# A new order of the steps at the start of four fused transformer blocks, with a table load ahead and four more zero matmuls

### Which function is being tuned?

```python
def block(x, f, *w):
    return x + layernorm(f(layernorm(x), *w))

def attention(x, w_qkv, b_qkv, w_dense, b_dense):      # 32 query heads, 8 key heads of 16
    q, k, v = split(x @ w_qkv.T + b_qkv)
    q, k = rope(q), rope(k)
    probs = softmax(where(causal, q @ k.T / 16, min))
    return (probs @ v) @ w_dense.T + b_dense

def experts(x, base_W, gate_W, lora_A, lora_B):        # the best 2 of 28, rank 8
    gate = softmax_of_top2(x @ gate_W.T)
    return x @ base_W.T + ((x @ lora_A.T) * gate * 2) @ lora_B.T

def taylor(x, ...):                                    # 6 orders, plus a gated FFN of 1248
    up, delta = x @ up_w.T, x @ gate_w.T - local_point
    out = up @ local_approx_output.T + sum((delta**m / m! * up) @ fuse_weight[m].T for m in 1..6)
    return out + (silu(x @ ffn_gate_w.T) * (x @ ffn_up_w.T)) @ ffn_down_w.T

def swiglu(x, w12, b12, w3, b3):
    x1, x2 = split(x @ w12.T + b12)
    return (silu(x1) * x2) @ w3.T + b3

x = block(x, attention); x = block(x, experts); x = block(x, taylor); x = block(x, swiglu)
```

### What was edited?

`ORDER` is a new list. VectorE's part now begins stats.0, norm.0, xlo.0, w.0, w.0.1, stats.1, where it began stats.0, norm.0, stats.1, w.0, w.0.1, norm.1, xlo.0. On ScalarE `norm.1` stands behind both halves of weights 1 and 2 instead of ahead of them, `bias.0` behind the first weights, and `w.6` ahead of the first `exp`. TensorE has 24 `warm` instead of 20, 11 of them ahead of the first transposes instead of 15, and transposes tile 1 behind the products `q` of tile 0. The rest of the list is reordered as well, with the same steps. ScalarE also gets one activation over eight zeros ahead of all its steps, which waits for VectorE's fill of the zeros alone; the load of its function table goes ahead of that one.

```diff
 ORDER = """
-stats.0 warm.0 warm.1 bias.0 warm.2 norm.0 warm.3 stats.1 warm.4 w.0 warm.5 warm.6 warm.7 w.0.1 xhi.0 norm.1
-xlo.0 w.1 w.1.1 warm.8 warm.9 w.2 w.2.1 warm.10 ropek.0 warm.11 evac.0 warm.12 warm.13 move.0 w.3 xhi.1 w.3.1
-w.4 warm.14 bias.0.1 w.4.1 lntr.0 warm.15 rope.0 w.5 qhi.0 warm.16 kv.0 kv.0.1 kkeep.0 evac.1 warm.17 xlo.1
-qkeep.0 qlo.0 qkeep.0.1 kv.0.2 lntr.1 kv.0.3 w.5.1 ropek.1 warm.18 warm.19 q.0 qkeep.0.2 q.0.1 max.0 qkeep.0.3
-max.1 q.0.2 exp.0 q.0.3 exp.1 phi.0 q.1 rope.1 kkeep.1 max.2 ktr.0 exp.2 plo.0 phi.1 exp.3 q.1.1 kv.1 max.3
-plo.1 kv.1.1 phi.2 max.4 kv.1.2 kv.1.3 q.1.2 qtr.0 qtr.0.1 qtr.0.2 ctx.1 qtr.0.3 plo.2 exp.4 scores.0 scores.1
...
+warm.0 stats.0 norm.0 xlo.0 w.0 xhi.0 w.0.1 bias.0 warm.1 stats.1 warm.2 warm.3 move.0 w.1 warm.4 warm.5 warm.6
+w.1.1 warm.7 w.2 warm.8 w.2.1 evac.0 warm.9 bias.0.1 warm.10 lntr.0 warm.11 warm.12 norm.1 warm.13 warm.20 kv.0
+w.3 w.3.1 kv.0.1 warm.21 ropek.0 warm.22 warm.23 w.4 rope.0 xlo.1 kv.0.2 warm.14 warm.15 kv.0.3 xhi.1 qlo.0
+w.4.1 w.5 qhi.0 warm.16 q.0 ropek.1 q.0.1 kkeep.0 max.0 evac.1 max.1 max.2 qkeep.0 plo.0 q.0.2 qkeep.0.1 w.5.1
+max.3 q.0.3 w.6 plo.1 w.6.1 rope.1 exp.0 plo.2 warm.17 max.4 lntr.1 ctx.1 max.5 qlo.1 plo.3 max.6 ktr.0 exp.1
+ctx.3 warm.18 kv.1 q.1 kv.1.1 warm.19 phi.0 kv.1.2 kv.1.3 qtr.0 qtr.0.1 qtr.0.2 max.7 plo.4 kkeep.1 phi.1
+scores.0 exp.2 plo.5 qkeep.0.2 max.8 scores.1 ktr.1 ctx.5 plo.6 max.9 q.1.1 probt.0 scores.2 qkeep.0.3 scores.3
+probt.1 phi.2 q.1.2 exp.3 qhi.1 plo.7 q.1.3 max.10 qtr.0.3 probt.2 ctx.7 exp.4 pv.0 plo.8 scores.4 pv.1 scores.5
+phi.3 max.11 probt.3 clo.0 exp.5 pv.2 scores.6 phi.4 qkeep.1 probt.4 qtr.1 max.12 pv.3 max.13 plo.9 scores.7
...
 """
...
         idle = sb(top, "warm_up_zeros", [P, H], F32R)
+        probe = sb(top, "table_probe", [1, 8], F32)
...
+            act.wait_ge(warm_ready, 1)
+            act.activation(probe[0:1, :], idle[0:1, 0:8].bitcast(F32), ACT.Copy)
             mine = {"norm": norm, "move": move, "w": w_hi_part, "orders": lambda t, n: orders(), "bias": lambda t, n: bias(n),
```

More of the change, by code:

```diff
@@ L104 @@
-g.1.13 u.1.12 hhi.0.6 htr.0.3 u.1.13 g.1.14 w.34.1 g.1.15 u.1.14 u.1.15 silu.1.3 hmul.1.3 hlo.1.6 hhi.1.6 d.0.12
-bstat.0.3 back.0.3 d.0.13 htr.1.3 d.0.14 d.0.15 d.1.12 d.1.13 bstat.1.3 d.1.14 move.1.1 d.1.15 back.1.3
+warm.0 stats.0 norm.0 xlo.0 w.0 xhi.0 w.0.1 bias.0 warm.1 stats.1 warm.2 warm.3 move.0 w.1 warm.4 warm.5 warm.6
+w.1.1 warm.7 w.2 warm.8 w.2.1 evac.0 warm.9 bias.0.1 warm.10 lntr.0 warm.11 warm.12 norm.1 warm.13 warm.20 kv.0
+w.3 w.3.1 kv.0.1 warm.21 ropek.0 warm.22 warm.23 w.4 rope.0 xlo.1 kv.0.2 warm.14 warm.15 kv.0.3 xhi.1 qlo.0
@@ new lines @@
+phi.3 max.11 probt.3 clo.0 exp.5 pv.2 scores.6 phi.4 qkeep.1 probt.4 qtr.1 max.12 pv.3 max.13 plo.9 scores.7
+exp.6 phi.5 exp.7 plo.10 phi.6 exp.8 probt.5 scores.8 phi.7 max.14 probt.6 qkeep.1.1 pv.4 bstat.0 pv.5 w.7 exp.9
+max.15 phi.8 scores.9 back.0 probt.7 exp.10 qtr.1.1 w.7.1 scores.10 chi.0 pv.6 probt.8 qtr.1.2 plo.11 xlo.0.1
+exp.11 phi.9 phi.10 pv.7 exp.12 max.16 w.8 qtr.1.3 w.8.1 exp.13 qkeep.1.2 qkeep.1.3 scores.11 probt.9 max.17
+ctxtr.0 scores.12 probt.10 ctx.11 dense.0 scores.13 w.9 dense.0.1 plo.12 dense.0.2 exp.14 scores.14 dense.0.3
@@ new lines @@
+exp.15 scores.15 phi.11 xhi.0.1 phi.12 w.9.1 probt.11 w.10 pv.8 pv.9 exp.16 probt.12 pv.10 lntr.0.1 scores.16
+scores.17 probt.13 phi.13 w.10.1 pv.11 move.1 exp.17 moeh.0 moeh.0.1 plo.13 moeh.0.2 moeh.0.3 max.18 route.0
+plo.14 base.0 max.19 scores.18 phi.14 hlo.0 exp.18 max.20 plo.15 plo.16 w.11 pv.12 probt.14 probt.15 hhi.0
+bstat.0.1 base.0.1 base.0.2 w.11.1 phi.15 scores.19 base.0.3 moet.0 scores.20 phi.16 probt.16 plo.17 pv.13
+back.0.1 exp.19 max.21 xlo.0.2 moed.0 pv.14 probt.17 probt.18 pv.15 plo.18 pv.16 probt.19 pv.17 lntr.0.2
@@ new lines @@
+scores.21 phi.17 max.22 orders.0 scores.22 w.12 tayin.0 probt.20 plo.19 scores.23 w.12.1 phi.18 probt.21 pv.18
+w.13 exp.20 tayin.0.1 tayin.0.2 xhi.0.2 tayin.0.3 w.14 ctx.15 max.23 probt.22 phi.19 pv.19 pv.20 exp.21 plo.20
+w.14.1 probt.23 g.0 plo.21 pv.21 g.0.1 phi.20 g.0.2 tayt.0 powers.0 plo.22 plo.23 pv.22 pv.23 ctxtr.1 ctx.19
+exp.22 phi.21 ctx.23 tayd.0 dense.1 exp.23 phi.22 w.15 dense.1.1 dense.1.2 dense.1.3 g.0.3 tayd.0.1 tayt.0.1
+phi.23 w.15.1 hhi.0.1 hlo.0.1 tayd.0.2 lntr.1.1 tayd.0.3 clo.1 chi.1 bstat.1 u.0 w.16 moeh.1 w.16.1 back.1
@@ new lines @@
+moeh.1.1 moeh.1.2 moeh.1.3 base.1 base.1.1 w.17 xhi.1.1 base.1.2 moet.1 hhi.0.2 xlo.1.1 base.1.3 moed.1 w.17.1
+u.0.1 u.0.2 u.0.3 route.1 tayd.0.4 lntr.1.2 hlo.1 tayd.0.5 tayd.0.6 w.18 htr.0 hlo.0.2 tayin.1 tayin.1.1 w.18.1
+tayin.1.2 tayin.1.3 d.0 bstat.1.1 g.1 d.0.1 g.1.1 g.0.4 hhi.1 silu.0 back.1.1 hmul.0 tayt.1 w.19 u.1 u.1.1
+w.19.1 w.20 tayd.1 xlo.1.2 tayd.1.1 xhi.1.2 d.0.2 g.1.2 u.1.2 tayt.1.1 tayd.1.2 tayd.1.3 powers.1 w.20.1 g.1.3
+w.21 hhi.0.3 w.21.1 g.0.5 w.22 hhi.1.1 g.0.6 g.0.7 w.22.1 u.1.3 w.23 tayd.1.4 hlo.1.1 tayd.1.5 tayd.1.6 silu.1
@@ new lines @@
+hhi.1.2 u.0.4 u.1.4 w.23.1 u.0.5 w.24 w.24.1 hlo.0.3 u.0.6 w.25 g.1.4 silu.0.1 hlo.1.2 u.0.7 u.1.5 hmul.1 d.0.3
+htr.1 w.25.1 g.1.5 hmul.0.1 g.0.8 w.26 g.0.9 w.26.1 u.1.6 u.0.8 d.1 w.27 g.1.6 hlo.1.3 g.1.7 w.27.1 g.0.10
+g.0.11 u.1.7 w.28 u.0.9 u.0.10 hhi.1.3 htr.0.1 hmul.1.1 u.0.11 hmul.0.2 w.28.1 w.29 d.1.1 w.29.1 w.30 d.0.4
+d.0.5 w.30.1 silu.1.1 silu.0.2 hlo.0.4 d.0.6 u.1.8 u.1.9 htr.0.2 d.0.7 hlo.0.5 hhi.0.4 d.1.2 hhi.0.5 hhi.1.4
+htr.1.1 d.1.3 d.0.8 d.0.9 bstat.0.2 w.31 hlo.1.4 g.1.8 w.31.1 d.1.4 silu.1.2 g.1.9 xhi.0.3 u.1.10 g.1.10 d.1.5
@@ L106 @@
+w.32 g.1.11 u.1.11 back.0.2 lntr.0.3 d.1.6 d.1.7 w.32.1 htr.1.2 g.0.12 g.0.13 hmul.1.2 d.1.8 d.1.9 xlo.0.3
+u.0.12 g.0.14 hhi.1.5 u.0.13 w.33 hlo.1.5 g.0.15 bstat.1.2 move.0.1 lntr.1.3 back.1.2 u.0.14 u.0.15 g.1.12
+xhi.1.3 w.33.1 w.34 g.1.13 xlo.1.3 silu.0.3 g.1.14 u.1.12 htr.0.3 hmul.0.3 w.34.1 g.1.15 u.1.13 u.1.14 hlo.0.6
+hhi.0.6 u.1.15 silu.1.3 d.0.12 hmul.1.3 d.0.13 hlo.1.6 htr.1.3 d.0.14 d.0.15 d.1.12 bstat.0.3 back.0.3 bstat.1.3
+d.1.13 d.1.14 hhi.1.6 move.1.1 d.1.15 back.1.3
 """
```

### Where does the old version spend its time?

How to read it: one execution, slowest core, us unless ns; L and a number is a source line. 1 busy time by engine, 2 the same in 40 slices (tenths; PEclk the granted TensorE clock), 3 DMA queues, 4 the chain that set the end, 5 groups by cost and what they waited for, 6 DMA issues and landing times. The chain is left out here.

```text
span 176.2 us, 2832 instructions; the slowest of 8 cores (172.8 to 176.2 us)
## 1 busy us (share of the span) xinstructions
PE 154.7 (88%) x972; PEld 123.6 (70%) x972; DVE 112.8 (64%) x255; ACT 106.8 (61%) x221; POOL 99.5 (56%) x99
## 2 busy tenths in 40 slices
PE   6739999679997996868899899999999999999980
PEld 5428897556766875655678688887688988878850
DVE  6158579799989999999473484702133119395584
ACT  0819879999999989881259743108394526127210
POOL 8622997002087974845058897505589965719311
PEclk9985999999999999999999999999999999999999
DMA  4988633400024453494203364420336663000002
GB/s 146 179 280 190 224 123 121 119 2 4 0 80 158 137 166 119 133 221 151 96 2 122 120 223 134 143 99 0 119 119 226 176 206 110 2 0 0 4 13 106
DMA packets 6354, 20.14 MB, mean 114 GB/s; under 512 B 706, under 2 KB 1090, under 8 KB 6340
## 3 DMA queue, kind: packets, MB, share of 16 engines
q1 hardware_dynamic: 6340, 19.96, 37.0%
HBM read 19.43 MB, written 0.52 MB: 113 GB/s over the span
## 5 line engine op out<-in xcount | busy, mean ns | idle before, releaser
L389 POOL TENSOR_TENSOR weights_hi_lo<-weights_raw,weights_hi_lo 128x512 fp32r<-128x512 f32 x63 | 79.6, 1288 | 37.2 <-ACT weights_hi_lo L439 37.0
L319 PE MATMUL bank<-weights_hi_lo,xT_hi_lo 128*128 128x512 f32 (+1 forms) x336 | 77.3, 369 | 5.2 <-DVE weights_hi_lo L574 1.9
L319 PEld LDWEIGHTS bank<-weights_hi_lo,xT_hi_lo 128*128 128x128 f32 x336 | 56.2, 193 | 16.9 <-POOL weights_hi_lo L389 3.0
L439 ACT ACTIVATE weights_hi_lo<-weights_raw 128x512 fp32r<-128x512 f32 x69 | 40.1, 630 | 15.9 <-PE bank L913 8.8
L484 ACT ACTIVATE probs<-bank,minus_max 128x128 f32<-128x128 f32 (+1 forms) x64 | 23.0, 460 | 0.5 <-DVE minus_max L636 0.3
L720 DVE TENSOR_TENSOR hT_hi_lo<-bank,hT_hi_lo 128x512 fp32r<-128x512 f32 (+3 forms) x14 | 8.1, 593 | 20.2 <-ACT hT_hi_lo L518 19.3
L920 PE MATMUL bank<-weights_hi_lo,hT_hi_lo 128*128 128x512 f32 x72 | 19.5, 399 | 0.0
L382 POOL TENSOR_TENSOR back_rstd<-back_mean_var,minus_half 128x1 f32<-128x1 f32 x8 | 4.4, 548 | 25.0 <-DVE back_mean_var L580 21.8
L913 PE MATMUL bank<-weights_hi_lo,hT_hi_lo 128*128 128x512 f32 (+1 forms) x66 | 17.6, 400 | 0.0
L327 PE MATMUL bank<-constants_f,probs 128*128 128x128 f32 x96 | 14.8, 277 | 3.1 <-DVE probs_lo L641 2.6
L641 DVE TENSOR_TENSOR probs_lo<-bank,probs_hi 128x512 f16<-128x512 f32 x24 | 16.3, 684 | 1.1 <-ACT probs_hi L492 0.9
(11 more groups left out here) (110 smaller groups left out, 204.4 us busy)
## 6 DMA issues: line engine op xcount, KB each, us to landing
weights_raw<-w SPq DMA_DIRECT2D x33, 512.0 KB, 4.1
weights_raw<-w SPq DMA_DIRECT2D x3, 256.0 KB, 4.8
x<-x SPq DMA_DIRECT2D x2, 256.0 KB, 5.4
late_rows<-rows SPq DMA_DIRECT2D x1, 512.0 KB, 6.4
out<-x SPq DMA_DIRECT2D x2, 256.0 KB, 2.0
constants_f<-cf SPq DMA_DIRECT2D x1, 147.5 KB, 3.1
constants_bf<-cb SPq DMA_DIRECT2D x1, 64.0 KB, 9.4
local_point<-rows SPq DMA_DIRECT2D x1, 64.0 KB, 4.5
```

The source lines that it names most:

```text
L319: ins = pe.matmul(bank, xT[t][:, a, k * P:(k + 1) * P], weight(name, k, b, per_pair), start=n == 0 and x == 0, stop=final and n == 3 and x ...
L389: pool.tensor_tensor(lo, full, hi.bitcast(F32), ALU.subtract).then_inc(w_lo, 1)
L439: act.activation(hi, full, ACT.Copy).then_inc(w_hi, 1)
```

### How long did it take before?

| what | value |
|---|---|
| time, median of 3 runs | 176.65 us (176.55 to 176.67) |
| the profiled execution: time, span of its slowest core (core 7) | 178.0 us, 176.2 us |
| spans of the 8 cores | 172.8 to 176.2 us |
| busy on core 7: PE, DVE, ACT, POOL | 154.7, 112.8, 106.8, 99.5 us |
| busy from 35 to 60 us on core 7: PE, DVE, ACT | 21.98, 23.88, 24.92 us of 25 |
| busy from 120 to 165 us on core 7: PE, DVE, ACT | 44.62, 19.34, 22.61 us of 45 |
| granted TensorE clock on core 7: 0 to 10, 10 to 20, 20 to 25 us | 1.00, 0.66, 1.00 |

### Faster or slower?

The kernel now needs 0.63% less time.

The changed kernel takes 175.54 us (median of 6 runs, 175.09 to 175.99) against 176.66 us (median of 6 runs) before: a ratio of 0.9937, 95% interval 0.9916 to 0.9958, or 1.1 us faster. The profiled execution took 175.68 us with a span of 173.9 us on its slowest core. 2.5 us had been forecast.

A forecast was written before the change was run, and what follows sets the result against it. Bound in turn by transfers and short chains between engines, by ScalarE and VectorE in the attention, then by TensorE; 176.65 - 2.5 (earlier attention opening) = 174.1 us, between 172.0 and 176.2 us in 8 of 10 cases.

The forecast's parts named there:

- the forecast gain at the start: Up to the first attention transposes: a late core should open the attention about 2.5 us earlier.
- A late second x tile no longer holds tile 0, and the attention opens earlier: Opening: VectorE splits tile 0's first weights before tile 1's statistics; a late core opens the attention about 2.5 us earlier.
- 176.65 - 2.5: Whole kernel: the time before, 176.65 us, less 2.5 us for the earlier attention opening on a late core, gives 174.1.
- "I expect nothing" from the other interleaving: Behind the first stretch: each engine's work is the same, only interleaved otherwise, so no gain or loss was expected.
- The table load off the path by 0.6 us, mostly hidden by later waits: Before the first normalisation: the 1.28 us load goes under the wait for x, saving some 0.6 us, much hidden later.
- The clock of the late cores, said to be worth about 2 us: Whole span: core 7's lower mean clock, 0.978 against 0.991, is worth about 2 us of full-speed TensorE time.
- The way to the slower side: Before q's transposes: tile 1's projections, held by late weights, delay them 1.5 us beyond the old start: 178.1 us; slower 0.10.

### Why was the prediction right in its direction and wrong in its sum?

The changed kernel is 1.1 us faster (0.9937, 0.9916 to 0.9958). The main cause is not the new order but a shift in memory: the tile of 32 bytes per partition that the early activation writes shifts the tiles declared behind it, and TensorE's products then start some 230 ns apart instead of 234 ns. The kernel before with an unused tile of that size and no other edit has a ratio of 0.9948 (0.9925 to 0.9970), 1.0 us faster. The changed kernel with that activation written into a tile which existed already, so that nothing is shifted, has 0.9993 (0.9959 to 1.0028): the new order, the early load and the four zero matmuls together bring nothing that can be measured. They gain about 1.0 us at the start and lose 1.0 us in the attention. So the direction came out right partly by luck: the forecast gain at the start is there but spent again, and what is left comes from a tile whose place in memory no step of the forecast looked at.

- **A late second x tile no longer holds tile 0, and the attention opens earlier: right.** With tile 1 moved behind tile 0 and no other part of the change, the old kernel had a ratio of 0.9948 (0.9921 to 0.9976), 1.0 us faster, and its cores' first exponentials, with which the attention opens, came at 24.9 to 26.2 us instead of 24.6 to 28.1 us. In the two profiled executions the transposes of q on the slowest core moved from 24.88 to 22.43 us, 2.45 us, as the forecast 2.5 us had it, and those executions differ by 178.0 - 175.68 = 2.3 us. What tile 1's move has to do with the changed kernel's early opening is less clear. With the whole new start and the old order behind it, first exponentials came at 25.2 to 27.1 us and the ratio, 0.9953 (0.9923 to 0.9983), is no more than the shift brings; there two steps of tile 1's products (`q.1.1`, `q.1.2`) stand between the transposes of q and the first scores. In the changed kernel they stand behind the first scores. No run shows how much of the earlier opening is due to tile 1's move and how much to these two steps.
- **176.65 - 2.5: the term was sized on an unusually late execution.** The 2.5 us came from core 7 of the profiled execution before, which took 178.0 us, and were taken off a median of 176.65 us. The profiled execution's own time stood in the table; it says that its slowest core was 1.35 us later than in a typical run. The execution profiled after was only 0.14 us later than its median. An estimate for a typical run is therefore 2.45 - 1.35 + 0.14 = 1.2 us, close to the 1.0 us that tile 1 behind tile 0 brings alone.
- **"I expect nothing" from the other interleaving: wrong.** The old order up to the first attention unit with the new order behind it had a ratio of 1.0064 (1.0040 to 1.0089), 1.0 us slower, and the time from the first exponential to the last matmul rose from 142.6 to 143.6 us. On core 6 TensorE's idle time in this stretch stayed at 11.0 us and its busy time rose from 131.6 to 132.6 us: the same two steps of tile 1 stand behind the first scores now, and the stretch has 199 instead of 192 of such 512-column matmuls. The cost, and that it is work and not waiting, is shown; that this work cost nothing in its old place, because TensorE waited there anyway, is only argued.
- **The table load off the path by 0.6 us, mostly hidden by later waits: the load did move, but not by the activation.** The 0.6 us were too many for the late core: its first normalisation started at 6.42 us, 0.4 us behind the last result that it needs from VectorE (5.80 + 0.20 us). With the activation and its tile taken out of the changed kernel the load of 1.28 us still ran at 0.73 us, because the new order already puts the normalisation ahead of the bias, whose waits the load had stood behind. That kernel's ratio was 0.9988 (0.9965 to 1.0012), the same as with the activation in an old tile. What the activation gave was its tile. No run had the new order with a late load, so how much later waits would hide stays open.
- **The clock of the late cores, said to be worth about 2 us: not what sets the end.** After the change the slowest core (173.9 us) had a mean granted clock of 0.998, while core 1 with 0.984 took 173.7 us. Their first exponentials came at 25.67 and 25.56 us, and from there both took the same 142.5 to 142.6 us. The four more zero matmuls were in no run by themselves.
- **The way to the slower side,** tile 1 delaying the opening beyond the old start, didn't come about: first exponentials are at 23.9 to 25.7 us after the change. The step was also misread. Tile 1's projections stood ahead of the transposes of q in the old order already; the new order puts fewer of them there, and those that it moved behind the opening are the work that the third step above left out.

The shift was in the diff, as a tile of 32 bytes among the declarations, and no step of the forecast priced it. The three terms, -1.0 us at the start (as with tile 1's move alone), +1.0 us in the attention and -1.0 us by the shift, add up to -1.0 us, beside the measured -1.1 us. In the two profiles the loss and the shift cancelled: both had 142.5 to 142.6 us behind the opening.

Two loads of ScalarE's table fewer (4 before, 2 after, 1283 ns each in the trace) don't show in the time either: the kernel with the old start and the new order behind it has 2 as well and is slower, and the changed kernel without the shift has 2 and is level with the one before. What they bring by themselves was not measured. The Trainium skill, page "ScalarE activation tables: per-element evaluation and per-set limits", section "What a function is on this engine", has two functions in different sets one load of 1283 ns apart; the trace agrees, with 1283 ns for each.

### What carries over to other kernels?

A new tile, however small, moves all that is declared behind it. When a change adds one, measure the old kernel with the bare declaration before any cause is assigned, and try the tiles that TensorE loads at a multiple of 64 bytes, which here was worth 1.0 us of 177. Where runs differ by how late transfers land, set the profiled execution's own time against the median before a duration of its slowest core enters a sum. A stretch that takes equally long before and after may hold two effects that cancel; half of a change at a time separates them.

### What was not expected of the hardware?

With `xT` and `hT` at multiples of 64 bytes (148288) instead of 32 bytes past one (148256), consecutive 512-column products with `xT` were 229.8 to 229.9 ns apart in three kernels and 233.5 to 234.2 ns in five, on core 4, whose granted clock was 1.00 from 120 to 165 us before and after the change. The products of 256 columns were 120.5 to 121.3 against 122.5 to 124.0 ns apart, and 116.2 to 117.4 against 119.4 to 119.7 ns without the distances over 150 ns. Recorded weight loads took 188 ns in both. Of a product's own operands only `xT` or `hT` moved; that other engines' accesses to the shifted tiles matter wasn't tried, nor any other shift. The Trainium skill, page "SBUF — State Buffer", section "Operand start alignment", has it that an operand must start at a multiple of its element size, 4 bytes for fp32. Both places satisfy this, and both kernels compute on them; the runs show that the speed differs all the same.
